# Small products of the first five and the last slots in halves, one half a beat, with a second buffer for the transposed input

**Profiler page.** How to read it: one execution, slowest core, us unless ns; L and a number is a source line. 1 busy time by engine, 2 the same in 40 slices (tenths; PEclk the granted TensorE clock), 3 DMA queues, 4 the chain that set the end, 5 groups by cost and what they waited for, 6 DMA issues and landing times.

```text
span 1571.0 us, 27600 instructions
## 1 busy us (share of the span) xinstructions
PE 1457.4 (93%) x9648; PEld 575.5 (37%) x9648; DVE 1379.2 (88%) x2361; ACT 1257.1 (80%) x2585; POOL 473.7 (30%) x674
## 2 busy tenths in 40 slices
PE   8898988999999999999999999999999998888886
PEld 7533333333333333333333333333333333332222
DVE  7888898899999999999999999999999998888872
ACT  3477887788888888888888888888888887778875
POOL 4313113243232233423233342323334241310212
PEclk9999999999999999999999999999999999999998
DMA  5222422232413333241333324233332424013220
GB/s 139 69 54 59 112 73 80 71 86 83 120 61 92 92 90 81 78 121 60 92 96 87 85 67 119 72 92 97 88 86 66 114 77 125 23 44 87 75 73 28
DMA packets 94217, 130.05 MB, mean 83 GB/s; under 512 B 21633, under 2 KB 37121, under 8 KB 94081
## 3 DMA queue, kind: packets, MB, share of 16 engines
q1 hardware_dynamic: 94080, 128.30, 30.5%
HBM read 39.72 MB, written 34.01 MB: 47 GB/s over the span
## 4 chain that ended last, share of the span: by engine, by line
PE 58%; DVE 34%; issue 3%; ACT 1%; SPq 1%; DMA 1%; POOL 0%; ACTq 0%; POOLq 0%; DVEq 0%
PE MX L769 22%; PE CT L808 21%; DVE top_past L956 19%; DVE top_own L956 10%; PE Z L749 2%; DVE hT L999 2%; DVE tanh_f L995 2%; PE Z L741 1%; PE Z L746 1%; PE SC L791 1%; PE Z L725 1%; PE Z L735 1%; PE Z L722 1%; PE Z L744 1%; SPq L525 1%
## 5 line engine op out<-in xcount | busy, mean ns | idle before, releaser
L854 ACT ACTIVATE probs<-SC 128x512 f32<-128x512 f32 x2024 | 1096.0, 603 | 224.5 <-PE SC L791 217.3
L956 DVE TENSOR_REDUCE top_own<-MX 128x1 f32<-128x512 f32 x1000 | 627.9, 682 | 85.9 <-PE MX L769 80.4
L956 DVE TENSOR_REDUCE top_past<-MX 128x2 f32<-128x512 f32 x1024 | 641.6, 683 | 57.4 <-PE MX L769 52.1
L769 PE MATMUL MX<-stack_k,stack_q 32*128 32x512 f32 x1000 | 307.7, 494 | 25.8 <-DVE top_own L956 23.1
L791 PE MATMUL SC<-stack_q,stack_k 32*128 32x512 f32 x1024 | 316.7, 494 | 1.7 <-DMA stack_q<-topT_own 1.7
L769 PE MATMUL MX<-stack_rk,stack_rq 32*128 32x512 f32 x960 | 295.5, 495 | 21.3 <-DVE top_past L956 18.8
L791 PE MATMUL SC<-stack_rq,stack_rk 32*128 32x512 f32 x960 | 304.1, 494 | 0.0
L808 PE MATMUL CT<-probs,past_values 128*32 128x512 f32 x2048 | 273.6, 606 | 6.4 <-ACT probs L854 6.2
L808 PE MATMUL CT<-probs,values 128*32 128x512 f32 x2048 | 272.7, 605 | 0.0
L769 PEld LDWEIGHTS MX<-stack_k,stack_q 32*128 32x128 f32 x1000 | 124.5, 181 | 322.5 <-DVE top_own L956 259.2
L769 PEld LDWEIGHTS MX<-stack_rk,stack_rq 32*128 32x128 f32 x960 | 122.4, 181 | 316.2 <-DVE top_past L956 250.4
(11 more groups left out here) (134 smaller groups left out, 1274.7 us busy)
## 6 DMA issues: line engine op xcount, KB each, us to landing
u_d<-U SPq DMA_DIRECT2D x92, 256.0 KB, 2.7
stack_q<-parts_q SPq DMA_DIRECT2D x64, 256.0 KB, 4.7
stack_k<-parts_k SPq DMA_DIRECT2D x64, 256.0 KB, 4.8
stack_rq<-parts_rq SPq DMA_DIRECT2D x60, 256.0 KB, 4.7
ctx_past<-u_d SPq DMA_DIRECT2D x60, 128.0 KB
inv_past<-inv_d SPq DMA_DIRECT2D x60, 128.0 KB
x_in<-x SPq DMA_DIRECT2D x16, 256.0 KB, 3.9
g_d<-g_new SPq DMA_DIRECT2D x16, 256.0 KB, 4.6
```

Source lines behind the costliest of these rows:

```text
L769: nc.tensor.matmul((MX[BANK[n]] if wide is None else (MX + SC)[wide])[:], qs[rows, group, st * 128:(st + 1) * 128], ks[rows, group, :], st ...
L854: nc.scalar.activation(probs[:, beat % PBUF, u, :], (SC[BANK[n]] if wide is None else all_banks[wide])[:], ACT.Exp, scale=SCALE).then_inc( ...
L956: nc.vector.tensor_reduce(top[kind][:, half, u, :, c, st], (MX[BANK[n]] if maxima_bank(s, n) is None else (MX + SC)[maxima_bank(s, n)])[:] ...
```

**Old kernel.**

- median of 3 runs: 1573.7 us
- profiled execution: 1572.85 us, span 1571.0 us
- TensorE (PE) busy: 1457.4 us, 93%
- VectorE (DVE) busy: 1379.2 us, 88%
- ScalarE (ACT) busy: 1257.1 us, 80%
- GpSimd (POOL) busy: 473.7 us, 30%
- chain that ended last: PE 58%, DVE 34%, issue 3%
- DMA: 130.05 MB, mean 83 GB/s

**Task.**

```python
xn = layernorm(x)                                   # (16, 512, 128)
q, k, v = heads(xn @ Wq + bq), heads(xn @ Wk + bk), heads(xn @ Wv + bv)
ctx = softmax(q @ k.T * SCALE) @ v
output = merge(ctx) @ Wo + bo
rq = heads(output @ Wrq + brq)
rk, rv = heads(past @ Wrk + brk), heads(past @ Wrv + brv)    # past: (2, 1, 256, 128)
rctx = softmax(rq @ rk.T * SCALE) @ rv              # once for each of the 2 past states
recursive = merge(rctx).mean(axis=0)
gate = sigmoid(concat(output, recursive) @ Wg + bg)
s = output * (1 - gate) + recursive * gate
g = silu((silu(xn @ wg.T) * (xn @ wu.T)) @ wd.T)    # hidden width 384, integer weights / 127
return x + s * g
```

**Modification.** In the first five slots with probabilities and in six of the last ones the tables are written out so that a beat has at most one half of a small product. Some products lie in another slot than before, and the stores of g move with them. The transposed input xnT gets a second buffer, with ScalarE's waits on the readers of the one before, and ctxT takes the place of inv_own instead of a buffer of its own, so that the next inv_own waits for the products that read ctxT. The stack of k for the last sequence is issued after the maxima of the sequence before it. The startup slots and the steady tables stay.

```diff
--- before.py
+++ after.py
@@ -201,36 +201,43 @@
              listed(("max own 0", 0), ("split q", 1), ("split k", 1), ("xn", 2)),
              listed(("load x", 2), ("max own 0", 0), ("stack q", 1), ("stack k", 1), ("store g", 0))),
         Slot(("own", 0), ("own", 1),
-             numbered((0, {5: "max own 1"}),
-                      (1, {**ffn(0, 1, 2, 3, 4, 6), 7: "ffn y", 13: "max own 0"}),
-                      (2, {8: "xnT", 9: "q", 11: "k", **ffn(12, 14, 15)})),
-             listed(("max own 1", 0), ("split q", 2), ("max own 0", 1), ("split k", 2)),
-             listed(("load x", 3), ("max own 1", 0), ("store g", 1), ("keep own 0", 0), ("max own 0", 1), ("stack q", 2),
-                    ("stack k", 2))),
+             {0: [("ffn gate 0", 1)], 1: [("ffn gate 1", 1)], 2: [("ffn up 0", 1)], 3: [("xnT", 2)], 4: [("q 0", 2)],
+              5: [("max own 1", 0)], 6: [("q 1", 2)], 7: [("k 0", 2)], 8: [("k 1", 2)], 9: [("ffn up 1", 1)],
+              10: [("ffn gate 2", 1)], 11: [("ffn gate 3", 1)], 12: [("ffn up 2", 1)], 13: [("max own 0", 1)],
+              14: [("ffn up 3", 1)], 15: [("ffn gate 4", 1)]},
+             listed(("max own 1", 0), ("split q", 2), ("split k", 2), ("max own 0", 1)),
+             listed(("load x", 3), ("max own 1", 0), ("keep own 0", 0), ("max own 0", 1), ("stack q", 2), ("stack k", 2))),
         Slot(("own", 1), ("own", 2),
-             numbered((0, {7: "o", 10: "rq"}), (1, {5: "max own 1"}),
-                      (2, {0: "ffn up 1", 2: "ffn gate 2", 3: "ffn up 2", 4: "ffn y", 8: "v", 13: "max own 0"})),
+             {0: [("ffn gate 5", 1)], 1: [("ffn up 4", 1)], 2: [("ffn up 5", 1)], 3: [("v 0", 2)], 4: [("v 1", 2)],
+              5: [("max own 1", 1)], 6: [("ffn y 0", 1)], 7: [("o 0", 0)], 8: [("o 1", 0)], 9: [("ffn y 1", 1)],
+              10: [("rq 0", 0)], 11: [("rq 1", 0)], 12: [("ffn gate 0", 2)], 13: [("max own 0", 2)], 14: [("ffn gate 1", 2)],
+              15: [("ffn up 0", 2)]},
              listed(("max own 1", 1), ("norm own", 0), ("xn", 3), ("max own 0", 2), ("split rq", 0)),
-             listed(("keep own 1", 0), ("sums own", 0), ("turn own", 0), ("max own 1", 1), ("store g", 2), ("keep own 0", 1),
+             listed(("keep own 1", 0), ("sums own", 0), ("turn own", 0), ("max own 1", 1), ("keep own 0", 1),
                     ("load x", 4), ("max own 0", 2), ("stack rq", 0)), {3: ("own", 0)}),
...
@@ -241,43 +248,48 @@
     return [
         odd_slot(L - 2),
         Slot(("past", L - 3), ("own", L - 1),
-             numbered((L - 3, {5: "max past 1"}), (L - 2, {11: "o", 14: "rq"}),
-                      (L - 1, {1: "v", 2: "ffn gate 2", 3: "ffn up 2", 13: "max own 0"}),
-                      (L, {4: "xnT", 7: "q", 8: "k", 9: "v"})) | {0: [("ffn up 3", L - 1)]},
+             {0: [("ffn up 3", L - 1)], 1: [("ffn gate 4", L - 1)], 2: [("ffn gate 5", L - 1)], 3: [("v 0", L - 1)], 4: [("xnT", L)],
+              5: [("max past 1", L - 3)], 6: [("q 0", L)], 7: [("q 1", L)], 8: [("k 0", L)], 9: [("k 1", L)], 10: [("o 0", L - 2)],
+              11: [("o 1", L - 2)], 12: [("rq 0", L - 2)], 13: [("max own 0", L - 1)], 14: [("rq 1", L - 2)], 15: [("v 1", L - 1)]},
              listed(("xn", L), ("max past 1", L - 3), ("norm own", L - 2), ("split q", L), ("split k", L), ("max own 0", L - 1)),
              listed(("keep own 1", L - 2), ("sums own", L - 2), ("store out", L - 4), ("load late", L - 3), ("turn own", L - 2),
                     ("keep past 0", L - 3), ("max past 1", L - 3), ("keep past 1", L - 3), ("sums past 0", L - 3),
-                    ("stack q", L), ("stack k", L), ("turn past 0", L - 3), ("keep past 2", L - 3), ("max own 0", L - 1)),
+                    ("stack q", L), ("turn past 0", L - 3), ("keep past 2", L - 3), ("max own 0", L - 1), ("stack k", L)),
              {3: ("own", L - 2), 11: ("past 0", L - 3)}),
         Slot(("own", L - 1), ("own", L),
-             numbered((L - 3, {12: "gate"}), (L - 1, {5: "max own 1", 2: "ffn y"}),
-                      (L, {**ffn(3, 4, 6, 8, 11, 14), 13: "max own 0"})),
+             {0: [("ffn up 4", L - 1)], 1: [("ffn up 5", L - 1)], 2: [("v 0", L)], 3: [("v 1", L)], 4: [("ffn y 0", L - 1)],
+              5: [("max own 1", L - 1)], 6: [("ffn y 1", L - 1)], 7: [("ffn gate 0", L)], 8: [("ffn gate 1", L)],
+              9: [("ffn up 0", L)], 10: [("gate 0", L - 3)], 11: [("gate 1", L - 3)], 12: [("ffn up 1", L)],
+              13: [("max own 0", L)], 14: [("ffn gate 2", L)], 15: [("ffn gate 3", L)]},
              listed(("split rq", L - 2), ("max own 1", L - 1), ("norm past", L - 3), ("mix", L - 3), ("max own 0", L),
                     ("gated", L - 3)),
-             listed(("keep past 3", L - 3), ("sums past 1", L - 3), ("stack rq", L - 2), ("turn past 1", L - 3),
-                    ("store g", L - 1), ("max own 1", L - 1), ("keep own 0", L - 1), ("max own 0", L)), {3: ("past 1", L - 3)}),
+             listed(("keep past 3", L - 3), ("sums past 1", L - 3), ("stack rq", L - 2), ("turn past 1", L - 3), ("max own 1", L - 1),
+                    ("store g", L - 1), ("keep own 0", L - 1), ("max own 0", L)), {3: ("past 1", L - 3)}),
         Slot(("own", L), ("past", L - 2),
-             numbered((L - 1, {8: "o", 11: "rq"}), (L, {5: "max own 1", 7: "ffn y"}), (L - 2, {13: "max past 0"})),
+             {0: [("ffn up 2", L)], 1: [("ffn up 3", L)], 2: [("ffn gate 4", L)], 3: [("ffn gate 5", L)], 4: [("ffn up 4", L)],
+              5: [("max own 1", L)], 6: [("ffn up 5", L)], 7: [("o 0", L - 1)], 8: [("o 1", L - 1)], 10: [("rq 0", L - 1)],
+              11: [("rq 1", L - 1)], 13: [("max past 0", L - 2)]},
              listed(("max own 1", L), ("norm own", L - 1), ("max past 0", L - 2), ("split rq", L - 1)),
              listed(("keep own 1", L - 1), ("sums own", L - 1), ("store out", L - 3), ("turn own", L - 1), ("max own 1", L),
-                    ("store g", L), ("keep own 0", L), ("max past 0", L - 2), ("stack rq", L - 1), ("load late", L - 2)),
+                    ("keep own 0", L), ("max past 0", L - 2), ("stack rq", L - 1), ("load late", L - 2)),
              {3: ("own", L - 1)}),
...
@@ -293,6 +305,7 @@
     steady = []
     for n in range(FIRST_PAIR, BATCH - 3):
         steady += [odd_slot(n), even_slot(n)]
+    steady[0].sync.insert(3, ("store g", FIRST_PAIR))
     return first_slots() + steady + last_slots()
 
 
@@ -329,7 +342,7 @@
         var_eps = sb("var_eps", [128, ST], F32)
         rstd = sb("rstd", [128, ST], F32)
         xn = sb("xn", [128, ST, H], F32)
-        xnT = sb("xnT", [128, S], F32)
+        xnT = [sb(f"xnT{p}", [128, S], F32) for p in range(2)]
 
         flat = {n: sb(f"flat_{n}", [128, S], F32) for n in ("q", "k", "rq")}
         parts = {n: sb(f"parts_{n}", [128, LANES, S], F32R) for n in ("q", "k", "rq")}
@@ -362,7 +375,8 @@
         inv_past = sb("inv_past", [128, PAST, S], F32)
 
         ctx_sum = inv_own[:].rearrange("p (s h) -> p s h", s=ST)
-        ctxT = sb("ctxT", [128, S], F32)
+
+        ctxT = inv_own
         oT = [sb(f"oT{p}", [128, S], F32) for p in range(3)]
         rT = sb("rT", [128, S], F32)
 
@@ -617,7 +631,7 @@
                     sp.wait_ge(inverted[which], i + 1)
                     sp.dma_start(inv_d[i, n], sums[which][:]).then_inc(inverses_kept[which], 16)
                     if i > 0:
-                        sp.wait_ge(ctxT_made if which == "own" else out_made, i)
+                        sp.wait_ge(*((filled["o"], 2 * i) if which == "own" else (out_made, i)))
                     sp.wait_ge(inverses_kept[which], 16 * i + 16)
                     rows = inv_d[i, n].rearrange("h (o s) -> h o s", o=1)
                     if which == "own":
@@ -717,12 +731,12 @@
                 elif kind == "xnT":
                     last = transposes(Z, xn)
                 elif kind == "q":
-                    last = nc.tensor.matmul(Zc, Wq, xnT[:, columns], start=True, stop=True)
+                    last = nc.tensor.matmul(Zc, Wq, xnT[i % 2][:, columns], start=True, stop=True)
...
@@ -876,7 +890,10 @@
                 elif kind == "past k":
                     nc.scalar.activation(flat["rq"][:], Z[:], ACT.Identity, bias=brk).then_inc(emptied[kind], 1)
                 elif kind == "xnT":
-                    nc.scalar.activation(xnT[:], Z[:], ACT.Copy).then_inc(emptied[kind], 1)
+                    if i > 1:
+                        act.wait_ge(filled["ffn up"], 2 * NB * (i - 1))
+                        act.wait_ge(filled["v"], 2 * i - 2)
+                    nc.scalar.activation(xnT[i % 2][:], Z[:], ACT.Copy).then_inc(emptied[kind], 1)
                 elif kind in ("q", "k", "rq"):
                     if i > 0:
                         act.wait_ge(split_steps[kind], (2 * i))
```

More of the change, by code:

```diff
@@ L215, in first_slots @@
                     ("load x", 4), ("max own 0", 2), ("stack rq", 0)), {3: ("own", 0)}),
         Slot(("own", 2), ("past", 0),
-             numbered((0, {13: "max past 0"}), (1, {7: "o", 10: "rq"}),
```

(39 more changed lines are left out.)

**Forecast.** The prediction took the loop between TensorE and VectorE over three score buffers as the bound. About two thirds of 25.5 us lost (14.6 + 10.9) would return: 1573.7 - 17 = 1557 us, in 8 of 10 cases 1549 to 1566 us.

**After the run.** Run time went down by 1.5%.

The kernel after takes 1546.67 us (median, 1545.98 to 1548.69) against 1571.03 us (1568.08 to 1574.16) of the kernel before: 24.4 us less, ratio 0.9847 with a 95% interval of 0.982 to 0.9874. The forecast was 1557 us with a range of 1549 to 1566 us. The forecast took its 17 us off 1573.7 us, the median of the three runs known then; the median of the four runs here is 2.7 us lower.

The account below looks back on a forecast made before the run.

Parts of the forecast that it names:

- What bounds the stretch: TensorE fills three score buffers, VectorE takes a maximum from each; two halves in one beat hold both up, up to 1.8 us.
- How much is lost there: Against the steady rate, first slots lose 20 tiles (14.6 us), 1280 to 1400 us loses 15 (10.9 us): 25.5 us together.
- the share of two thirds: Of the 25.5 us lost in first and last slots, about two thirds, some 17 us, was expected back.
- The moved stack of k: In the last slots, moving it behind the maxima's transfer only shortens a wait already in the 15 tiles; no own size.
- The base: Time of the kernel before from which the forecast took its 17 us: 1573.7 us.
- The last 120 us: Stretch before the end, with 169 exponentials, no worse than steady: nothing to give.
- The way in which it would not be faster: VectorE's operation count per slot costs, not clustering; spread beats make more short waits, tail slots lose 2 us: 1575 us.

**Why the prediction was wrong.**

The main cause of the gain is that a beat with two halves cost far more over a beat with one (3.61 against 2.92 us in the first slots) than an empty beat saved (2.63 us), and that the change replaces pairs and empty beats by single halves. In the eight slots that changed most TensorE's idle time fell from 43.1 us (396.6 us of slots less 353.5 us busy) to 19.5 us (373.4 less 353.9), and that is the whole difference of 23.2 us. The experiment behind it is the kernel with the halves put back together in equally level slots: 1577.9 us, where the kernel before took 1572.2 and the changed one 1546.7. The 6 us above the kernel before are TensorE's clock, of which that kernel had 34 us at half; in runs of equal mean clock it took 0.4 to 2.8 us less than the kernel before, and by these runs that is all that levelling the slots, the second buffer and the moved transfers are worth in sum.

- **What bounds the stretch.** The prediction named the loop between TensorE and VectorE over three score banks, with halves clustered in one beat holding it up and leaving the next beats unused. Right: with pairs the weight loads for the maxima waited 103.8 us in 240 us of the first slots, with single halves 85.1 us, with the pairs back 106.1 us.
- **How much is lost there.** It priced the loss against the steady rate at 25.5 us, 14.6 in the first slots and 10.9 near the end. In sum this was a fair measure: 11.4 us came in the first five slots and 11.9 us in three of the last ones. It was low, as its first stretch starts at 80 us and slot 1 at 58 us; by slots, against 46.05 us, the mean of the two kinds of steady slots, the loss was 16.9 us in the first five and 11.3 us in the three, 28.2 us. The spread slots, at 44.5 to 47.7 us, lie within 1.3 us of the steady 45.7 to 46.4 us. Only the second slot stayed out, at 51.9 us.
- **The step that failed is the share of two thirds.** The prediction expected some 17 of the 25.5 us back, because the number of small parts and their operations on VectorE stay and because the slot with the last own sequence becomes denser. That slot went from 8 to 12 tasks and from 47.7 to 45.0 us; the fifth went from 6 to 16 tasks and from 48.3 to 47.7 us. Added tasks in empty beats are nearly free: 24 extra half products for TensorE alone lengthened the slots with empty beats by 0.3 us in all, and 24 extra VectorE operations of 0.48 us by 1.3 us, against 5.7 and 6.8 us in beats that already had a task. The discount had no row behind it. In the traces these eight slots gave back 23.2 us, 0.82 of the 28.2 us that they had lost, and all of it in the kernel without the wait of the next point (368.4 us for eight slots, 46.05 us each). The whole kernel gained 24.4 us where 17 were forecast.
- **What it did not see is the wait that took a part back.** VectorE's reciprocal of the first own sums stands at a fixed place, the end of the fourth beat of the second slot. The beats before it became shorter, but the sums come behind the transfers of the stacks and of U, at 117.4 us. VectorE waited 2.96 us (2.21 us before), TensorE stood still 2.73 us behind it, and the granted clock was 0.51, the lower of its two levels, for the 7 us after. With the reciprocal one beat later, and nothing else changed, the kernel took 1542.5 us and the slot 46.9 us. So the forecast had luck here: without this wait it would have been off by 4 us more.
- **The moved stack of k.** The prediction counted the wait that it shortens into its tiles and gave it no size. It was a stop of TensorE of 1.75 us at the end of slot 27, and it is gone. With the pairs put back slot 27 still took 46.1 us for 49.5 us before, so 3.4 of its 4.0 us don't come from single halves but from this stop and from the four halves that moved out of the slot.
- **The base.** The forecast of 1557 us missed by 10.3 us, and 2.7 us of that are the median before, 1573.7 us from three runs and 1571.0 us from four. The range was missed by less than that, by 2.3 us; the gain was mis-sized by 7 us all the same.
- **The last 120 us.** It said that they have nothing to give. This holds nearly: they gave 0.5 us in slots 30 and 31 and 0.5 us in the last. From the start of the last exponential to the end of the span it is another 1.9 us less (14.5 us for 16.4), but that isn't the change's: with the reciprocal one beat later, and the same tables there, it is 16.8 us.
- **The way in which it would not be faster** was that the number of VectorE's operations in a slot counts and not their clustering. The number stayed and the time fell, and with clustering restored it rose again by 31 us, about 6 of them by the clock.

How the cost of a real task divides is not settled. Its product alone costs 0.24 us in a full beat and its kind of operation on VectorE alone 0.28 us; together that is 0.52 us, and a second half costs 0.7 us or more. ScalarE's part and the hand-over through the one bank Z were not separated. Nor was the change tried with one xnT buffer or a ctxT of its own; the trace after shows no wait for either, and the kernel with the pairs back has both and gains at most 2.8 us.

**What to carry to other kernels.**

When two engines pass tiles round a short ring, price small work by what its beat already holds: the time of beats with none, one and two tasks can be counted off in the trace, and their differences tell what spreading is worth. If the steady part of the same kernel already runs spread out, its rate is the forecast for the other parts, without a discount unless a row asks for one. Then look at the operations at fixed places that wait for a transfer: what makes the beats before them shorter makes that wait longer.

**What the runs showed of the hardware.**

A stop of TensorE can cost more than its length. After it had been idle for 2.73 us (busy 5.81 of 7 us) the granted clock was 0.51 for the next 7 us, a matmul of 32x512 took 0.79 us for 0.50, and removing a wait of 2.96 us shortened the slot by 5.0 us. Not every stop does that: in the kernel before, the same reciprocal waited 2.21 us, TensorE stood still 1.45 us, and the clock stayed at 1.00. It also stayed there behind the stop of 1.75 us at 1320 us, after which TensorE was busy for only 4.49 of 7 us:

```profile
1320.00:1327.00 7.00, 4.49 (x33) 1.49 (x33) 5.13 (x9) 4.74 (x10) 0.83 (x1) 1.00 0.14 52
```

The page "TensorE: Matmul & The Clock Gate" of the Trainium skill says in its Part 1 that a hardware monitor passes fewer clock pulses to the array depending on how busy it has been lately; the traces agree as far as the clock fell, to 0.50 and 0.51, only behind stretches with idle time, but stretches as idle went by without a fall.

The kernel with the halves rejoined shows the fall after 4.79 busy us of 7 and 2.71 of 4, with 10 and 13 us at half clock. That is why one must compare a small difference between two such kernels slot by slot, or in runs of equal mean clock: the stretches at half clock, which come and go with stops of a few microseconds, move the whole by several microseconds.
